# Pair searches moved up to the step of the key searches, and tile 2 started one step later, in a fused token-mixing, attention and product-key kernel

## The chip, the cores and the metric

The kernel runs on one core of a Trainium2 chip. The metric is the device time of one execution in microseconds (us). The kernel before took 1056.01 us, the median of three runs (1055.90 to 1056.55).

## The reference, cut to what matters

All in float32, 64 x 16 = 1024 token rows of 128 values, in 8 tiles of 128 rows.

```python
h = einsum('bg,egp->bep', x, weight * mask) + bias          # 64 x 5000 by 16 x 5000 x 128
h = h + attention(_layernorm(h))     # project, fast_ff, ffn, fast_ff: two delta-rule attentions, a feed-forward between
# the product-key layer, on q_tok = _layernorm(h):
qh = (q_tok @ Wq.T + bq).reshape(-1, H, 2, HALF)
s, idx = jax.lax.top_k(einsum('nhcf,hcef->nhce', qh, keys), K)        # key searches: 8 best of 128, 16 times a row
all_scores = (s[:, :, 0, :, None] + s[:, :, 1, None, :]).reshape(-1, H, K * K)
all_idx = (idx[:, :, 0, :, None] * E + idx[:, :, 1, None, :]).reshape(-1, H, K * K)
best_s, best_pos = jax.lax.top_k(all_scores, K)                        # pair tops: 8 best of 64 pairs, 8 times a row
indices = jnp.take_along_axis(all_idx, best_pos, axis=-1)              # pair numbers: 64 rows of the table for each token
vals = gelu(einsum('nd,nhkd->nhk', q_tok, w_down[indices])) * softmax(best_s)
out = einsum('nhk,nhkd->nd', vals, w_up[indices])
```

## The kernel before, in words

A first phase (to about 138 us) streams 118 MB of weights through a ring and multiplies them. Then the eight tiles run through a software pipeline. Each engine has its own instruction stream in program order, and each of ScalarE (ACT), VectorE (DVE) and TensorE (PE) has a function `step(f, m, t, c, d)` that works on up to five tiles at once:

- f: first attention of tile f (`project`, `maxima`, `scale_keys`, `move_scores` and so on, index 0), up to `add_first`.
- m: the feed-forward of tile m (`feed_in`, `end_feed`), then keys and queries of its second attention.
- t: the second attention of tile t (index 1) in the first half of the step, `add_second`, the norm, `product_queries`, and the key searches `key_tops(t, 0..3)` in the second half.
- c: what is chosen of tile c. Before the change this begins with `pair_tops(c)` (L686) and `pair_numbers(c)` (L708) in the first half of the step; the last instruction of the latter (L721) writes the numbers and increments `idx_ready`. Then `weights(c)`, and the dot products `dot(experts, c, 0..5)` of the gathered rows (L742), each followed in time by `gelu`, `gate`, `diagonals` and the matmuls `up(c, 0..2)`.
- d: the rest of tile d, `dot(late, d, 6)`, `dot(late, d, 7)`, `up(d, 3..7)` and `finish(d)`.

A tile's index moves by one from step to step: f, m, t, c and d are five successive tiles. Steps with a `None` fill and empty the pipeline. The order of the work is written out by hand; on each engine an instruction that waits holds up all that stand behind it.

GpSimd (POOL) has its own program, `gather(t, n)` (L277). It waits for `idx_ready` of tile t, copies the numbers (L283), and issues 64 indirect DMAs (L291), one for each of a row's 64 choices. The destination `ring` holds one tile, so before each quarter of a tile it also waits for `up_done` of the same quarter of the tile before. A dot of part p waits until the 8 gathers of that part have landed.

```python
step(0, None, None, None, None)
step(1, 0, None, None, None)
step(2, 1, 0, None, None)
step(3, 2, 1, 0, None)
with dve.Fori(2, TILES - 2) as t:
    step(t + 2, t + 1, t, t - 1, t - 2)
step(None, TILES - 1, TILES - 2, TILES - 3, TILES - 4)
step(None, None, TILES - 1, TILES - 2, TILES - 3)
```

I call the ten steps of the kernel before A, B, C, D (unrolled), E to H (four turns of the loop), I and J. Behind J stands a tail that chooses for the last tile and ends tiles 6 and 7. In the text "key searches" are `key_tops`, "pair work" is `pair_tops` and `pair_numbers` together, and "numbers of tile k" is the moment when L721 has written them.

Of the kernel before, what the change touches and what calls it, by code (L numbers as in the profile page):

```python
# [30 lines left out]
ALU = mybir.AluOpType  # L31
# [47 lines left out]
def build(nc, weight, x_t, mask, packed, bias, rows, fconst, iconst, table, h_dram, out):  # L79
    with ExitStack() as ctx:  # L80
# [223 lines left out]
        def _(act):  # L304
# [56 lines left out]
            def move(t, l, p, dst, n, width=P, halves=(0, 1)):  # L361

                for f in halves:
                    act.wait_ge(product[l][f], at(t, PRODUCTS, p))
                    nc.scalar.activation(dst[f][:, :, :], bank(SOLVE[f][n], 0, H // 2 * width),  # L365
                                         ACT.Copy).then_inc(moved_c[l][f], 1)
# [17 lines left out]
            def top_exp(t):  # L384
                act.wait_ge(top_shifted, t + 1)
                nc.scalar.activation(w_exp[:, :, :], shifted[:, :, :], ACT.Exp).then_inc(top_exped, 1)
# [14 lines left out]
            def step(f, m, t, c, d):  # L401
# [21 lines left out]
                    move(t, 1, P_T4T, t4t, 0)  # L423
                if f is not None:
                    move_norm(f, 1)
                if c is not None:
                    top_exp(c)
                if f is not None:
                    beta(f, 0)
                if t is not None:  # L430
# [35 lines left out]
                if f is not None:  # L466
                    move(f, 0, P_T8T, t8t, 0)
                    move(f, 0, P_Y, y, 1, D)
                if c is not None:
                    gelu(c, 1)  # L470
                if m is not None:
# [16 lines left out]

            step(0, None, None, None, None)
            step(1, 0, None, None, None)  # L490
            step(2, 1, 0, None, None)
            step(3, 2, 1, 0, None)
            with act.Fori(2, TILES - 2) as t:
                step(t + 2, t + 1, t, t - 1, t - 2)
            step(None, TILES - 1, TILES - 2, TILES - 3, TILES - 4)
            step(None, None, TILES - 1, TILES - 2, TILES - 3)
            top_exp(TILES - 1)
            for m in range(3, PARTS):
                if m == 6:
                    gelu(TILES - 2, 3)  # L500
# [11 lines left out]
        def _(dve):  # L512
# [158 lines left out]
            def key_tops(t, q):  # L671

                c, lo = q // 2, 4 * (q % 2)
                dve.wait_ge(scores_ready, at(t, 4, q + 1))
                hold()
                src = bank(SCORE_BANK[q])
                for i in range(4):
                    second.did(v.max(best[:, c, lo + i, :], src[:, P * i:P * (i + 1)]))
                second.settle(alone=True)
                for i in range(4):  # L680
                    last = v.max_index(besti[:, c, lo + i, :], best[:, c, lo + i, :], src[:, P * i:P * (i + 1)])
                    if i < 3:
                        second.did(last)
                last.then_inc(scores_used, 1)
# [39 lines left out]
            def weights(t):  # L724

                dve.wait_ge(top_exped, t + 1)
                chosen.did(v.tensor_reduce(w_sum[:, :], w_exp[:, :, :], AX.X, ALU.add))
                chosen.settle()
                chosen.did(v.reciprocal(w_rec[:, :], w_sum[:, :]))
                chosen.settle()  # L730
                chosen.did(v.scalar_tensor_tensor(w_now[:, :].rearrange("p (h k) -> p h k", h=H), w_exp[:, :, :], 0.5,
                                                  w_rec[:, :].unsqueeze(2).broadcast_to([P, H, K]),
                                                  ALU.mult, ALU.mult))
                chosen.settle()

            def dot(line, t, m):

# [61 lines left out]
            def step(f, m, t, c, d):  # L799


                for line, tile in ((first, f), (middle, m), (second, t), (chosen, c), (experts, c), (late, d)):
                    if tile is not None:
                        line.start(tile)
                layer_norms((middle, 2, xs_m) if m is not None else None,
                            (first, 0, tile_of(f)) if f is not None else None)
                if t is not None:
                    move_scores(t, 1)
                    move_outs(t, 1)
                if c is not None:  # L810
                    pair_tops(c)
                if t is not None:
                    move_masked(t, 1, P_A2, a2, 0, m2, halves=(0,))
                if m is not None:
# [7 lines left out]
                    end_feed(m)  # L822
                if f is not None:
                    layer_norms((first, 1, xs[:, :]))
                if c is not None:
                    pair_numbers(c)
                if t is not None:
                    move_masked(t, 1, P_A4, a4, 1, m4)
                if f is not None:
# [50 lines left out]
                if t is not None:  # L880
                    key_tops(t, 2)
                    key_tops(t, 3)
                if c is not None:
                    dot(experts, c, 2)
                    dot(experts, c, 3)
                    cube(experts, 1)
# [18 lines left out]

            step(0, None, None, None, None)
            step(1, 0, None, None, None)
            step(2, 1, 0, None, None)
            step(3, 2, 1, 0, None)
            with dve.Fori(2, TILES - 2) as t:  # L910
                step(t + 2, t + 1, t, t - 1, t - 2)
            step(None, TILES - 1, TILES - 2, TILES - 3, TILES - 4)
            step(None, None, TILES - 1, TILES - 2, TILES - 3)
            late.start(TILES - 2)
            experts.start(TILES - 1)
            chosen.start(TILES - 1)
            pair_tops(TILES - 1)
            pair_numbers(TILES - 1)
            dot(late, TILES - 2, 6)
            dot(late, TILES - 2, 7)  # L920
            cube(late, 3)
            gate(late, TILES - 2, 3)
            dve.wait_ge(val_ready, at(TILES - 2, CHUNKS, CHUNKS))
            weights(TILES - 1)
            hand_over_query()
            finish(TILES - 2)
            for c in range(CHUNKS - 1):
                dot(experts, TILES - 1, 2 * c)
# [13 lines left out]
        def _(pe):  # L942
# [318 lines left out]

            step(0, None, None, None, None)
            step(1, 0, None, None, None)
            step(2, 1, 0, None, None)
            step(3, 2, 1, 0, None)
            with pe.Fori(2, TILES - 2) as t:
                step(t + 2, t + 1, t, t - 1, t - 2)
            step(None, TILES - 1, TILES - 2, TILES - 3, TILES - 4)
            step(None, None, TILES - 1, TILES - 2, TILES - 3)
# [70 lines left out]
```

## Time and profile before

| what | value |
|---|---|
| median of 3 runs | 1056.01 us |
| the profiled execution | 1058.27 us, its span 1056.5 us |
| mean granted TensorE clock | 0.88 |
| busy share of the span | PE 72%, DVE 62%, POOL 47%, ACT 42% |
| gathers (L291) | 512, 964 ns each, 493.8 us in all |
| DMA | 118.66 MB, 112 GB/s over the span |

The span reaches from the first to the last instruction that was profiled, and 1.8 us of the execution lie outside it. Engines are busy for two thirds of the time at most, so the sums of busy time do not tell what ends last. That is read from the list of waits and from the timelines of POOL and DVE.

### The profile page before, as it was taken

To read this page: it belongs to the slowest core of one execution; us is meant where nothing else is said; L and a number is where in the kernel's file an instruction comes from. 1 tells how busy PE (TensorE), PEld (TensorE's weight loads), DVE (VectorE), ACT (ScalarE), POOL (GpSimd) and SP (SyncE) were. 2 spreads that over 40 slices of the span, in tenths; PEclk is the share of its full clock that TensorE was granted. 3 is DMA by queue.
4 is the path that set the end of the run, shared out by engine and by line. 5 is a ranking of instruction groups with operands and counts; after the bars stand their busy time and mean duration, and the time that the engine had idled before them with its cause. 6 is when DMAs were issued, how large, how long until landed. Compare 5 with 4: busy or idle time off the path is not lost.

```text
span 1056.5 us, 16623 instructions
## 1 busy us (share of the span) xinstructions
PE 763.1 (72%) x5048; PEld 615.3 (58%) x5048; DVE 652.4 (62%) x2877; ACT 446.0 (42%) x1540; POOL 495.9 (47%) x524
## 2 busy tenths in 40 slices
PE   3777739598888878896989799888977558515224
PEld 1111118386777768795878688677967457414214
DVE  3778743346567767785777677687776656534122
ACT  0000014345553655556476556635583453323123
POOL 0000000000002776677377657737776777777773
PEclk9999968789999998998899899988998869857667
DMA  9999840000000333333133323313333333333332
GB/s 344 370 373 373 294 149 2 0 1 2 1 2 21 105 105 92 86 108 100 50 105 107 90 60 107 104 51 100 107 106 86 107 106 100 108 102 102 105 105 60
DMA packets 55599, 118.66 MB, mean 112 GB/s; under 512 B 9056, under 2 KB 38376, under 8 KB 55144
## 3 DMA queue, kind: packets, MB, share of 16 engines
q0 software_dynamic: 24576, 67.14, 22.0%
q1 hardware_dynamic: 29976, 46.38, 12.6%
q10 hardware_dynamic: 976, 4.35, 1.1%
q8 instruction: 26, 0.43, 0.2%
q14 instruction: 45, 0.37, 0.1%
HBM read 116.78 MB, written 1.05 MB: 112 GB/s over the span
## 4 chain that ended last, share of the span: by engine, by line
POOL 35%; PE 19%; issue 15%; DVE 14%; DMA 11%; ACT 4%; DVEq 0%; POOLq 0%; SPq 0%; PEldq 0%; ACTq 0%; PEld 0%
POOL ring L291 35%; DMA ring<-weight 8%; PE ps L1022 8%; ACT eqk L342 2%; DVE ring L556 2%; DMA ring<-table,idx_now 2%; PE ps L1136 2%; DVE rs L597 1%; PE ps L961 1%; PE ps L1016 1%; DVE rs L600 1%; DVE mask_mem L742 1%; PE ps L984 1%; PE ps L987 1%; DVE u L650 1%
## 5 line engine op out<-in xcount | busy, mean ns | idle before, releaser
L291 POOL DMA_INDIRECT ring<-table,idx_now x512 | 493.8, 964 | 160.8 <-issue 152.7
L1136 PE MATMUL ps<-ring,mask_mem 128*128 128x128 f32 x1024 | 151.6, 311 | 123.2 <-ACT mask_mem L398 121.8
L1136 PEld LDWEIGHTS ps<-ring,mask_mem 128*128 128x128 f32 x1024 | 143.0, 224 | 130.0 <-ACT mask_mem L398 109.4
L742 DVE SCALAR_TENSOR_TENSOR mask_mem<-ring,q_now 128x128 f32<-128x128 f32 x512 | 114.1, 287 | 125.1 <-DMA ring<-table,idx_now 124.9
L283 POOL COPY idx_now<-idx_all 128x64 uint32 (+1 forms) x8 | 1.9, 236 | 385.9 <-DVE idx_all L721 385.6
L398 ACT ACTIVATE mask_mem<-fc_sb,val 128x128 f32<-128x128 f32 x512 | 155.4, 405 | 9.1 <-DVE val L760 7.5
L556 DVE TENSOR_TENSOR ring<-ring,mask_mem 128x1024 f32<-128x1024 f32 x78 | 90.9, 1221 | 24.3 <-DMA ring<-weight 24.3
L961 PE MATMUL ps<-ring,x_mem 128*64 128x512 f32 x312 | 87.0, 649 | 25.7 <-DVE ring L556 23.1
L342 ACT ACTIVATE eqk<-ps,nmax 128x64 f32<-128x64 f32 x256 | 76.4, 342 | 12.2 <-DVE nmax L609 12.2
L961 PEld LDWEIGHTS ps<-ring,x_mem 128*64 128x64 f32 x312 | 17.1, 141 | 96.3 <-DVE ring L556 92.6
L365 ACT ACTIVATE t<-ps 128x512 f32<-128x512 f32 x64 | 37.2, 596 | 83.1 <-PE ps L1022 53.4
L390 ACT ACTIVATE th<-g_ 128x16 f32<-128x16 f32 (+1 forms) x33 | 7.2, 219 | 152.6 <-DVE g_ L752 152.5
L662 DVE COPY_PREDICATED a<-ic_sb,ps 128x512 f32<-128x512 int32 x64 | 45.6, 729 | 40.2 <-PE ps L1022 38.3
L1022 PE MATMUL ps<-t,u_raw 128*128 128x128 f32 x512 | 66.1, 284 | 2.0 <-ACT t L365 2.0
L1022 PEld LDWEIGHTS ps<-t,u_raw 128*128 128x128 f32 x512 | 62.7, 200 | 4.1 <-ACT t L365 4.1
L1022 PEld LDWEIGHTS ps<-rhs_v,t8t 128*128 128x128 f32 x512 | 60.2, 191 | 3.4 <-issue 1.9
L1022 PE MATMUL ps<-rhs_v,t8t 128*128 128x64 f32 x512 | 62.1, 274 | 0.0
L342 ACT ACTIVATION_READ_ACCUMULATOR eqk<-ps,nmax 128x1 f32 x256 | 60.1, 235 | 0.0
L317 ACT ACT_TABLE_LOAD x1 | 1.3, 1283 | 129.7 <-PEq L967 129.7
L609 DVE TENSOR_REDUCE nmax<-ps 128x8 f32<-128x512 f32 x32 | 22.1, 689 | 34.7 <-PE ps L992 25.9
L742 DVE DVE_READ_ACCUMULATOR mask_mem<-ring,q_now 128x1 f32 x512 | 41.6, 81 | 0.0
L365 ACT ACTIVATE t8t<-ps 128x512 f32<-128x512 f32 x32 | 19.1, 597 | 48.8 <-PE ps L1022 48.8
(139 smaller groups left out, 1393.7 us busy)
## 6 DMA issues: line engine op xcount, KB each, us to landing
ring<-weight SPq DMA_DIRECT2D x26, 1536.0 KB, 12.2
ring<-table,idx_now POOLq DMA_INDIRECT x512, 2.8
mats<-packed ACTq DMA_DIRECT2D x1, 2820.0 KB, 9.4
mask_mem<-mask SPq DMA_DIRECT2D x1, 2496.0 KB
x_mem<-x_t SPq DMA_DIRECT2D x1, 1248.0 KB
mats<-packed ACTq DMA_DIRECT2D x1, 845.0 KB, 7.4
h_dram<-h_cols SPq DMA_DIRECT2D x2, 256.0 KB, 3.2
h_tok<-h_dram SPq DMA_DIRECT2D x1, 512.0 KB, 4.0
```

The costliest lines, as they stand in the source:

```text
L291: pool.indirect_dma_start(out=rows_got[:, s, :], out_offset=None, in_=table, in_offset=bass.IndirectOffsetOnAxis(ap=idx_now[:, n, s:s + 1] ...
L342: nc.scalar.activation(eqk[:, j, :], bank((KB, QB)[n], D * h, D * (h + 1)), ACT.Exp, bias=nmax[:, j:j + 1], accum_out=esum[:, j:j + 1]).th ...
L365: nc.scalar.activation(dst[f][:, :, :], bank(SOLVE[f][n], 0, H // 2 * width), ACT.Copy).then_inc(moved_c[l][f], 1)
L398: last = nc.scalar.activation(diag[:, m % 2, k, :], ident, ACT.Copy, scale=val[:, s:s + 1])
L556: v.tensor_tensor(w, w, m.unsqueeze(1).broadcast_to([P, S // 2, P]), ALU.mult).then_inc(masked, 1)
L597: line.did(v.scalar_tensor_tensor(rs2, rs, var2, rs, ALU.mult, ALU.mult))
L609: v.tensor_reduce(nmax[:, j:j + H], bank((KB, QB)[n]).rearrange("p (j d) -> p j d", d=D), AX.X, ALU.max, negate=True).then_inc(nmax_ready[ ...
L662: v.copy_predicated(dst[f][:, :, :], masks(m), four(f, n)).then_inc(moved_v[l][f], 1)
L742: line.did(v.scalar_tensor_tensor(prod[:, k, :], rows_got[:, s, 0:P], 1.0, q_now[:, :], ALU.mult, ALU.mult, accum_out=xd[:, s - CS * c:s - ...
L961: last = nc.tensor.matmul(summed(half, j), x_mem[:, B * c:B * (c + 1)], w[:, S // 4 * j:S // 4 * (j + 1), k, :], start=False, stop=(c == G ...
L1022: last = mm(bank(SOLVE[g][n], w * i, w * (i + 1)), lhs[:, i, :], rhs[:, i, :], start=True, stop=True)
L1136: last = mm(bank(UP, 0, P), diag[:, m % 2, k, :], rows_got[:, s, P:2 * P], start=(s == 0), stop=(s == SLOTS - 1))
```

## The change

Three things change. `pair_tops` and `pair_numbers` work on tile t instead of c and stand directly behind `key_tops(t, 3)` on DVE, so the numbers of a tile come one step earlier (with `top_exp` on ACT, behind the moves of `P_Y` of the first attention). The tail loses both. And the list of steps is another one: tile 2's first attention begins one step later, so there are six unrolled steps ahead of the loop in place of four, and the loop turns three times in place of four: eleven steps in all.

```diff
@@ act, step
-                if c is not None:
-                    top_exp(c)
...
                     move(f, 0, P_Y, y, 1, D)
+                if t is not None:
+                    top_exp(t)
                 if c is not None:
                     gelu(c, 1)
@@ act, dve and pe, the list of steps (act shown)
             step(1, 0, None, None, None)
-            step(2, 1, 0, None, None)
-            step(3, 2, 1, 0, None)
-            with act.Fori(2, TILES - 2) as t:
+            step(None, 1, 0, None, None)
+            step(2, None, 1, 0, None)
+            step(3, 2, None, None, 0)
+            step(4, 3, 2, 1, None)
+            with act.Fori(3, TILES - 2) as t:
                 step(t + 2, t + 1, t, t - 1, t - 2)
             step(None, TILES - 1, TILES - 2, TILES - 3, TILES - 4)
             step(None, None, TILES - 1, TILES - 2, TILES - 3)
-            top_exp(TILES - 1)
@@ dve, weights
-                chosen.did(v.tensor_reduce(w_sum[:, :], w_exp[:, :, :], AX.X, ALU.add))
-                chosen.settle()
+                experts.did(v.tensor_reduce(w_sum[:, :], w_exp[:, :, :], AX.X, ALU.add))
+                experts.settle()
...
@@ dve, step
-                for line, tile in ((first, f), (middle, m), (second, t), (chosen, c), (experts, c), (late, d)):
+                for line, tile in ((first, f), (middle, m), (second, t), (chosen, t), (experts, c), (late, d)):
...
                     move_outs(t, 1)
-                if c is not None:
-                    pair_tops(c)
                 if t is not None:
                     move_masked(t, 1, P_A2, a2, 0, m2, halves=(0,))
...
                     layer_norms((first, 1, xs[:, :]))
-                if c is not None:
-                    pair_numbers(c)
                 if t is not None:
                     move_masked(t, 1, P_A4, a4, 1, m4)
...
                     key_tops(t, 2)
                     key_tops(t, 3)
+                    pair_tops(t)
+                    pair_numbers(t)
                 if c is not None:
                     dot(experts, c, 2)
                     dot(experts, c, 3)
@@ dve, tail
             experts.start(TILES - 1)
-            chosen.start(TILES - 1)
-            pair_tops(TILES - 1)
-            pair_numbers(TILES - 1)
...
             dve.wait_ge(val_ready, at(TILES - 2, CHUNKS, CHUNKS))
+            hand_over_query()
             weights(TILES - 1)
-            hand_over_query()
```

Steps A and B stay. I call the nine that follow C' = (-,1,0,-,-), D' = (2,-,1,0,-), E' = (3,2,-,-,0), F' = (4,3,2,1,-), G', H', I' (the loop, t = 3, 4, 5), J' = (-,7,6,5,4) and K' = (-,-,7,6,5).

DVE in the first half of a full step of the kernel before (from the masks of the second attention to the second mask pair; `mask_mem<-best` to `posf<-pos` is `pair_tops`):

```order
L656 TENSOR_TENSOR s_m<-ps,fc_sb 128x512 x2
L688 TENSOR_TENSOR mask_mem<-best 128x512
L691 CAST bestf<-besti 128x128
L694 MAX top<-mask_mem 128x8 x8
L696 TENSOR_TENSOR shifted<-top 128x64
L699 MAX_INDEX topi<-top,mask_mem 128x8 x8
L702 TENSOR_SCALAR pos<-topi 128x64
L703 TENSOR_SCALAR pos<-topi 128x64
L705 CAST posf<-pos 128x128
L662 COPY_PREDICATED a_0<-ic_sb,ps 128x512
```

In the changed kernel `COPY_PREDICATED a_0` follows `s_m` directly there, and the eight rows between them have gone to the second half.

DVE in the second half of the changed kernel's full step, from the end of the pair work on (`idx_all` are the numbers, L743 the dots, `rhs_v` is `add_right` of the first attention, for which TensorE's last solve waits, `nmax` the maxima of tile m):

```order
L717 TENSOR_TENSOR mask_mem<-mask_mem,bestf 128x512
L720 TENSOR_REDUCE half_i<-mask_mem 128x64
L722 SCALAR_TENSOR_TENSOR idx_all<-half_i 128x64
L743 SCALAR_TENSOR_TENSOR mask_mem,xd<-ring,q_now 128x128 x16
L749 TENSOR_TENSOR g_<-xd 128x16
L751 TENSOR_SCALAR g_<-g_ 128x16
L753 TENSOR_TENSOR g_<-g_,xd 128x16
L669 TENSOR_TENSOR rhs_v<-ps,rhs_v 128x256 x2
L758 SCALAR_TENSOR_TENSOR g_<-th,xd 128x16
L761 TENSOR_TENSOR val<-g_,w_now 128x16
L610 TENSOR_REDUCE nmax<-ps 128x8 x2
```

Before, the same dots stood directly behind the key searches; now all of the pair work stands ahead of them, of `add_right` and of the maxima.

DVE in the second half of the added step E' (between the masks of tile 3's first attention, where a full step has its key searches):

```order
L657 TENSOR_TENSOR s_m<-ps,fc_sb 128x512 x2
L663 COPY_PREDICATED a_0<-ic_sb,ps 128x512
L663 COPY_PREDICATED a_1<-ic_sb,ps 128x512
L867 TENSOR_TENSOR res<-mask_mem,h_tok 128x128
L770 TENSOR_TENSOR h_tok<-ps,h_tok 128x128
L663 COPY_PREDICATED a_0<-ic_sb,ps 128x512
L663 COPY_PREDICATED a_1<-ic_sb,ps 128x512
```

No key search and no pair work stands in this step: it makes no numbers.

## Rows read from the trace of the kernel before

**Rows 1.** Whom POOL waited for (us in total, times, longest us):
```profile
POOL idx_now L283 <- DVE idx_all L721: 385.6, 6, 335.1
```
**Rows 2.** Timeline of POOL: first gather of tiles 0, 5, 7 (start, us, ...):
```profile
336.74 1.11 POOL L291 DMA_INDIRECT ring<-table,idx_now  x1 [0.90 <-POOL idx_now L283]
...
798.24 0.97 POOL L291 DMA_INDIRECT ring<-table,idx_now  x1 [0.91 <-POOL idx_now L283]
...
962.73 0.97 POOL L291 DMA_INDIRECT ring<-table,idx_now  x1 [0.91 <-POOL idx_now L283]
```
**Rows 3.** Timeline of DVE, starts of steps B, C, D, E, F, G and I:
```profile
187.44 0.29 DVE L791 TENSOR_TENSOR mask_mem<-xs,ps 128x128 f32<-128x128 f32 x1 [4.49 <-PE ps L1098]
...
243.42 0.29 DVE L791 TENSOR_TENSOR mask_mem<-xs,ps 128x128 f32<-128x128 f32 x1 [0.77 <-PE ps L1098]
...
312.85 0.29 DVE L791 TENSOR_TENSOR mask_mem<-xs,ps 128x128 f32<-128x128 f32 x1 [0.77 <-PE ps L1098]
...
402.86 0.29 DVE L581 BATCH_NORM_STATS2 stats<-mask_mem 128x6 f32<-128x128 f32 x1
...
495.68 0.29 DVE L581 BATCH_NORM_STATS2 stats<-mask_mem 128x6 f32<-128x128 f32 x1 [3.37 <-issue]
...
498.16 0.22 DVE L587 TENSOR_SCALAR var<-mv 128x1 f32<-128x1 f32 x2 [1.64 <-issue]
...
590.73 0.29 DVE L581 BATCH_NORM_STATS2 stats<-mask_mem 128x6 f32<-128x128 f32 x1 [3.69 <-issue]
...
778.65 0.29 DVE L581 BATCH_NORM_STATS2 stats<-mask_mem 128x6 f32<-128x128 f32 x1
```
**Rows 4.** Timeline of DVE, end of step F, from its last key search:
```profile
567.00 0.29 DVE L681 FIND_INDEX8 besti<-best,ps 128x8 uint32<-128x128 f32 x1
...
575.46 0.69 DVE L609 TENSOR_REDUCE nmax<-ps 128x8 f32<-128x512 f32 x1 [2.25 <-PE ps L992]
...
583.90 0.29 DVE L742 SCALAR_TENSOR_TENSOR mask_mem<-ring,q_now 128x128 f32<-128x128 f32 x1 [2.88 <-DMA ring<-table,idx_now]
```
**Rows 5.** Timeline of DVE, step F: first and last of both pair functions:
```profile
504.98 0.68 DVE L688 TENSOR_TENSOR mask_mem<-best 128x512 f32<-128x512 f32 x1
...
509.20 0.23 DVE L705 CAST posf<-pos 128x128 f32<-128x128 uint32 x1
...
515.22 0.68 DVE L712 TENSOR_TENSOR mask_mem<-posf,fc_sb 128x512 f32<-128x512 f32 x1
...
519.67 0.23 DVE L721 SCALAR_TENSOR_TENSOR idx_all<-half_i 128x64 f32 x1
```
**Rows 6.** Windows: stretch, length, busy PE, PEld, DVE, ACT, POOL, clock, DMA:
```profile
504.80:519.40 14.60, 14.59 (x117) 14.35 (x115) 12.76 (x54) 6.23 (x17) 2.46 (x3) 0.89 0.10 29
```
**Rows 7.** Windows, end of step D, just behind a wait of PE (columns as above):
```profile
392.00:399.00 7.00, 5.79 (x26) 5.67 (x27) 2.06 (x5) 2.37 (x4) 5.22 (x6) 0.51 0.39 112
```
**Rows 8.** Timeline of DVE, marks in steps A, C, D and I:
```profile
164.67 0.73 DVE L649 COPY_PREDICATED t2t<-ic_sb,ps 128x512 f32<-128x512 int32 x1 [3.61 <-ACT u_raw L365]
...
276.70 0.29 DVE L779 TENSOR_TENSOR h_tok<-res,ps 128x128 f32<-128x128 f32 x1 [2.50 <-PE ps L1098]
...
350.06 0.29 DVE L779 TENSOR_TENSOR h_tok<-res,ps 128x128 f32<-128x128 f32 x1 [2.43 <-PE ps L1098]
...
376.65 0.29 DVE L681 FIND_INDEX8 besti<-best,ps 128x8 uint32<-128x128 f32 x1
...
399.70 0.29 DVE L742 SCALAR_TENSOR_TENSOR mask_mem<-ring,q_now 128x128 f32<-128x128 f32 x1 [5.60 <-DMA ring<-table,idx_now]
...
832.87 0.29 DVE L681 FIND_INDEX8 besti<-best,ps 128x8 uint32<-128x128 f32 x1
```
**Rows 9.** Page, groups of instructions: all 64 parts of the matmuls `up`, 16 records each:
```profile
L1136 PE MATMUL ps<-ring,mask_mem 128*128 128x128 f32 x1024 | 151.6, 311 | 123.2 <-ACT mask_mem L398 121.8
```
**Rows 10.** Windows beside gathers, DVE busy and DVE nearly idle:
```profile
545.90:560.00 14.10, 13.35 (x119) 12.79 (x118) 10.90 (x67) 10.69 (x34) 10.75 (x12) 1.00 0.37 108
...
1010.00:1024.00 14.00, 5.32 (x32) 5.12 (x32) 1.80 (x16) 2.42 (x9) 10.62 (x12) 0.74 0.36 106
```

More of the change, by code:

```diff
@@ L726, in weights @@
                 dve.wait_ge(top_exped, t + 1)
-                chosen.did(v.tensor_reduce(w_sum[:, :], w_exp[:, :, :], AX.X, ALU.add))
-                chosen.settle()
-                chosen.did(v.reciprocal(w_rec[:, :], w_sum[:, :]))
-                chosen.settle()
-                chosen.did(v.scalar_tensor_tensor(w_now[:, :].rearrange("p (h k) -> p h k", h=H), w_exp[:, :, :], 0.5,
+                experts.did(v.tensor_reduce(w_sum[:, :], w_exp[:, :, :], AX.X, ALU.add))
+                experts.settle()
+                experts.did(v.reciprocal(w_rec[:, :], w_sum[:, :]))
+                experts.settle()
+                experts.did(v.scalar_tensor_tensor(w_now[:, :].rearrange("p (h k) -> p h k", h=H), w_exp[:, :, :], 0.5,
                                                   w_rec[:, :].unsqueeze(2).broadcast_to([P, H, K]),
                                                   ALU.mult, ALU.mult))
-                chosen.settle()
+                experts.settle()
             def dot(line, t, m):
@@ L907, in _ @@
             step(1, 0, None, None, None)
-            step(2, 1, 0, None, None)
-            step(3, 2, 1, 0, None)
-            with dve.Fori(2, TILES - 2) as t:
+            step(None, 1, 0, None, None)
+            step(2, None, 1, 0, None)
+            step(3, 2, None, None, 0)
+            step(4, 3, 2, 1, None)
+            with dve.Fori(3, TILES - 2) as t:
                 step(t + 2, t + 1, t, t - 1, t - 2)
@@ L1263, in _ @@
             step(1, 0, None, None, None)
-            step(2, 1, 0, None, None)
-            step(3, 2, 1, 0, None)
-            with pe.Fori(2, TILES - 2) as t:
+            step(None, 1, 0, None, None)
+            step(2, None, 1, 0, None)
+            step(3, 2, None, None, 0)
+            step(4, 3, 2, 1, None)
+            with pe.Fori(3, TILES - 2) as t:
                 step(t + 2, t + 1, t, t - 1, t - 2)
```

## The prediction

> **What bounds the kernel now.** I read four views. First, whom POOL waited for: it stood 385.6 us before copies of numbers, 335.1 of them for tile 0, so 50.5 us in between the other tiles [rows 1]. Second, POOL's timeline: from tile 5 to tile 7 the first gathers are 164.5 us apart, 82.2 a tile, back to back; but from tile 0 to tile 5 it is 461.5 us, 92.3 a tile [rows 2]. The reader is to see that POOL sets the pace from tile 5 on, and not before. The end then hangs on one number: the span ends 258.3 us behind the first gather of tile 5 (1056.5 - 798.24). Third, the starts of DVE's steps: 95 us for a loop step (495.68 to 590.73), with a gap of 3.4 to 3.7 at the branch back and of 1.6 behind it, and no such gap where the loop is entered (402.86) or left (778.65) [rows 3]. Fourth, DVE at the end of step F: one wait for a gather, 2.88 us [rows 4]. So the loop is a cycle (numbers, 48 gathers, last dot, next step, numbers), but only 2.9 us of it is slack that faster gathers can give back. Without gathers a step would still take 92.2.
>
> **The pair work.** In step F it runs from 504.98 to 509.43 and from 515.22 to 519.90: 4.45 + 4.68 = 9.1 us of DVE [rows 5]. Where it stands now it costs almost nothing: beside it PE is busy 14.59 of 14.60 us [rows 6], and what DVE does next waits for PE's queue. Taking it out there gives a loop step nothing. Where it goes, DVE is what others wait for: from the last key search (567.29) to the maxima of 575.46 it has one wait, 2.25 us for PE's `queries`, which stand on PE behind the last solve of the first attention, and this waits for `add_right` [rows 4]. The pair work now stands ahead of `add_right`, so this wait moves along and isn't filled. Queued behind it on DVE are the dots, `add_right`, both maxima, the scalings (for which PE's turns and ACT's exponentials wait), `add_first`, dot 5. The full 9.1 us land on the step.
>
> PE now stands idle for some 9 us there. Behind a wait of PE the granted clock was 0.51 over 7 us, the level of 1.2 GHz [rows 7]. The last solve and `queries` fill about 3 us at 2.4 GHz, so this adds 0 to 3, and ACT's move of the turned queries, now ahead of the last `gelu`, 0 to 1. I take 1.8, the middle.
>
> From the last key search to the next step it is 23.4 us (567.29 to 590.73); less the branch gap 3.7 and the gather wait 2.9, 16.8; with 1.8, **18.6** behind the pair work.
>
> **The steps, one after the other** (in us from the span's start; A and B stay, so C' starts at 243.4):
>
> - C': C without tile 2. A first attention alone takes 22.8 from its first mask to its end (164.67 to 187.44) [rows 3, 8]; C needs 33.3 to `add_second`, because tile 2 is woven in. C' reaches it at 270.9 (first mask 247.2, + 22.8, + 0.9 for the feed-forward). Then norm, queries and four key searches, by C's distances without tile 2's masks and solves, to 290.4, and 9.1: **numbers of tile 0 at 299.5**, where it was 335.5. C' ends at 306.5, by the last scalings of tile 1.
> - D': D took 90.0, less 9.6 in three waits for gathers, the largest 5.60 [rows 3, 8], because tile 0 is gathered from 301 on. No tile m, -6; the pair work leaves the first half, where it held up PE's `A2` product (37.2 in D against 33.3 in C to `add_second`), -3.9, and comes back, +9.1: 79.6. Numbers of tile 1 at 372, before the gathers of tile 0 end (301 + 81 = 382). D' ends at 386.
> - E', the added step: its two attentions and feed-forward are those of B, 56.0 [rows 3]. It adds five `up` of 2.4 us on PE (151.6 / 64) [rows 9] with their diagonals on ACT, two dots and `finish`. Bounds: 0 if all lie in B's waits, 12 if the five `up` come in full on the path. I take 6.5: `up` 3 to 5 lie mostly in waits for the norms, 6 and 7 stand on PE ahead of the first attention's blocks. **62.5**, to 448.5. It makes no numbers.
> - F': 33.3 to `add_second` as in C, then 26.9 to the last key search as in D (350.06 to 376.94) [rows 8], 9.1: numbers of tile 2 at 517.8. End 536.4.
> - G': F's 71.6 from start to last key search (495.68 to 567.29), less 1.6 as the loop is entered without gaps; + 9.1: tile 3 at 615.5, end 634.1.
> - H': + 3.4 for the branch, + 71.6 + 9.1: tile 4 at 718.2, end 736.8. I' likewise: **numbers of tile 5 at 820.9**.
>
> Its first gather starts 1.2 later, at 822.1, against 798.24: **+23.9**. Here both ends of the ledger show: POOL starts 36 us earlier and loses 60, because tile 1's gathers are done by 463 and tile 2's numbers exist at 518 only.
>
> **From there POOL sets the pace again**, if tiles 6 and 7 are in time. J' is I (54.5 from 778.65 to its last key search, gather waits counted in [rows 3, 8]): tile 6 at 820.9 + 18.6 + 54.5 + 9.1 = 903.1, when tile 5's gathers end at 903; it should be some us earlier, since the waits in I go. K' is shorter than J': tile 7 by 985.3 at the latest, POOL free at 986.5. The branches back number two in place of three, which is in the sum. The ring's waits for `up` don't bite: the nearest (tile 6's second quarter, needed at 923) comes 3 us ahead. The tail loses pair work that lay beside gathers: 0.
>
> Span 1056.5 + 23.9 = 1080.4; execution 1058.27 + 23.9 = 1082.2. The median of the runs is 2.3 below the profiled execution, so I give 1056.0 + 23.9 = **1080**. A measurement of this kernel can tell 0.2% (2.1 us) from no change.
>
> **The port of POOL, a rule against the change.** The pair work of tiles 6 and 7 now lies beside gathers that set the end. Rows: 12 gathers took 10.75 us while DVE was busy 10.90 of 14.1 (dots and other two-operand work), and 12 took 10.62 where it was busy 1.80 of 14.0 [rows 10]: 0.01 us each, so my term is 0. The Trainium skill, "SBUF — State Buffer", on the shared port pair, says that a DVE instruction with two SBUF inputs shuts out a GpSimd instruction that reads SBUF for its whole length. By that rule the five such instructions of each tile's pair work would hold POOL up (rival 2); the rows speak against it.
>
> **Rivals.**
>
> 1. *The pair work is absorbed* (faster). Five copies outside tile 5's own chain (C', D', F', G', H') are worth 45.5, and the slow clock of three tails 5.4. If the waits behind it (2.25 for `queries`, and those of the next step's norms and diagonals) soak them up in full, tile 5 starts at 771 and the end is 1029; it decides at 23.9 of these 50.9, 4.8 us a step. For: DVE is busy 62% of the span only. Against: from the last key search on DVE waits 2.25 us only, for something that itself waits for DVE. Chance 0.10, with times from 1029 to 1053. In its extreme POOL would run without a pause from tile 0: 301 + 7 x 82.2 + 93.8 = 970; tile 2's numbers would have to be there at 465, during E', and nothing in the order allows it: 0.02 of these.
> 2. *POOL is shut out by DVE's pair work*: 2 tiles x 5 instructions x 0.69 (two of them in [rows 5]) = 6.9: 1087. Chance 0.04.
> 3. *The slow clock spreads*: with 9 us of idle a step PE is at 1.2 GHz for 7 us more each time [rows 7], and the turns and the next step's `up` and `turn_norm` join the path: + 3 to 4 in each of F', G', H', and J' late for tile 6: + 12, 1092. Chance 0.12.
> 4. *Nothing to measure*: E' takes its lower bound of 56 (-6.5), the clock costs nothing (-5.4) and a quarter of the pair work is absorbed (-12): 1056. Chance 0.04.
> 5. The forecast: 0.70, from 1068 to 1092 by itself (E' 56 to 68.5, three tails of 0 to 4, C' and D' together +-4, not all at one end).
>
> Faster 0.12 (rival 1 and some of 4), same 0.03, slower 0.85. The range is 1064 to 1094: own bounds of the forecast, rivals 2 and 3.
>
> **What would show it right or wrong.** POOL: first gather of tile 0 near 301, tile 1 near 383 back to back, then a wait of about 54 us for tile 2's numbers, waits of 14 to 21 before tiles 3, 4 and 5, none before 6 and 7. DVE: loop steps of 101 to 103 us where they took 95, no waits for gathers in D' to J'; E' of about 62. PE: a wait of 9 us for `rhs_v` in every step with a first attention and key searches. It is wrong if tile 5's first gather is at or before 798, if the loop steps stay at 95, or if POOL waits between tiles 5 and 7.

## The result and the profile after

The change makes the kernel **slower by 2.3%**: 1081.32 us (median of 4 runs, 1078.45 to 1082.86) against 1056.28 (1055.9 to 1057.35), a ratio of 1.0232 with a 95% interval of 1.0208 to 1.0256. The profiled execution took 1082.86 us, its span is 1081.1. Forecast were 1080 and a span of 1080.4.

First POOL, whom it waited for (us in total, times, longest us):

```profile
POOL idx_now L283 <- DVE idx_all L722: 358.0, 2, 300.3
POOL ring L291 <- issue: 152.9, 491, 1.1
POOL ring L291 <- PE ps L1134: 54.3, 10, 11.5
```

The first line answers to [rows 1]: tile 0's numbers come 35 us earlier, and only one other tile is waited for, tile 2. The third is new. L1134 is `up`: POOL stands 54.3 us inside a tile's gathers, since a quarter of the ring comes free when `up` of the tile before has read it. (Before it was 0.6 us.) POOL's timeline shows where (start, us, ..., in brackets the idle time before and what ended it):

```profile
521.93 0.34 POOL L283 COPY idx_now<-idx_all 128x64 uint32 x1 [57.69 <-DVE idx_all L722]
...
643.89 0.94 POOL L291 DMA_INDIRECT ring<-table,idx_now  x1 [4.66 <-PE ps L1134]
...
695.29 0.94 POOL L291 DMA_INDIRECT ring<-table,idx_now  x1 [11.53 <-PE ps L1134]
716.48 0.35 POOL L283 COPY idx_now<-idx_all 128x64 uint32 x1 [0.34 <-DMA ring<-table,idx_now]
...
816.71 1.06 POOL L291 DMA_INDIRECT ring<-table,idx_now  x1 [0.91 <-POOL idx_now L283]
...
841.94 0.95 POOL L291 DMA_INDIRECT ring<-table,idx_now  x1 [5.39 <-PE ps L1134]
...
883.21 0.95 POOL L291 DMA_INDIRECT ring<-table,idx_now  x1 [1.31 <-PE ps L1134]
...
905.67 0.97 POOL L291 DMA_INDIRECT ring<-table,idx_now  x1 [0.92 <-POOL idx_now L283]
...
987.51 0.97 POOL L291 DMA_INDIRECT ring<-table,idx_now  x1 [0.91 <-POOL idx_now L283]
```

A tile's second quarter waits about 5 us, its last one up to 11.5, and the next copy then comes right behind the last landing (716.48). Against [rows 2], tile 5's first gather is 18.5 us later (816.71 against 798.24), from tile 5 to tile 7 it is 170.8 us in place of 164.5, +6.3, and the rest is 0.2 shorter (93.6 against 93.8): 24.6, the difference of the spans.

DVE, the end of step H' (answers to [rows 4, 5]): last key search, first pair instruction, numbers, second maxima, start of I':

```profile
706.31 0.29 DVE L682 FIND_INDEX8 besti<-best,ps 128x8 uint32<-128x128 f32 x1
...
706.51 0.67 DVE L689 TENSOR_TENSOR mask_mem<-best 128x512 f32<-128x512 f32 x1
...
715.67 0.23 DVE L722 SCALAR_TENSOR_TENSOR idx_all<-half_i 128x64 f32 x1
...
726.18 0.69 DVE L610 TENSOR_REDUCE nmax<-ps 128x8 f32<-128x512 f32 x1 [4.34 <-PE ps L990]
...
739.01 0.29 DVE L582 BATCH_NORM_STATS2 stats<-mask_mem 128x6 f32<-128x128 f32 x1 [3.17 <-issue]
```

PE at the same place, the last solve and `queries`:

```profile
720.65 3.68 PE L1020 MATMUL ps<-rhs_v,t8t 128*128 128x64 f32 x16 [8.56 <-DVE rhs_v L669]
724.12 2.02 PE L990 MATMUL ps<-mats,mask_mem 128*128 128x512 f32 x2
```

The pair work takes its 9.3 us (706.60 to 715.90), PE waits 8.56 us meanwhile, runs the last solve in 3.68 us, and the wait for `queries` didn't shrink from 2.25 but grew to 4.34. Two windows of after (10 us in the end of step G', 7 at the start of H'), then one of before at the start of F (length, busy PE, PEld, DVE, ACT, POOL, clock, DMA share, GB/s):

```profile
620.10:630.10 10.00, 7.91 (x37) 6.07 (x38) 5.53 (x35) 4.97 (x31) 7.56 (x9) 0.50 0.35 100
...
640.10:647.10 7.00, 3.67 (x25) 2.94 (x26) 6.45 (x29) 4.47 (x15) 2.60 (x3) 1.00 0.14 42
```
```profile
495.70:502.70 7.00, 4.37 (x18) 3.71 (x18) 4.87 (x27) 2.60 (x9) 5.18 (x6) 0.50 0.39 111
```

The half clock is not new: before it stood at the start of steps F to H and once more, for 3.4 us, just ahead of `add_second`; now it stands at the end, and the whole first half of G' to I' runs at full clock.

### The profile page after: what moved, and what is told of

The parts are those of the page before. It is cut to its first block and busy times, and to the rows that moved or that the text cites. A ratio compares the mean times of both kernels' runs of the same rounds, so it can differ in the third digit from the quotient of the medians.

```text
span 1081.1 us, 16410 instructions
## 1 busy us (share of the span) xinstructions
PE 774.8 (72%) x5048; PEld 619.3 (57%) x5048; DVE 657.8 (61%) x2877; ACT 447.4 (41%) x1540; POOL 493.0 (46%) x524
## 5 line engine op out<-in xcount | busy, mean ns | idle before, releaser
L1134 PE MATMUL ps<-ring,mask_mem 128*128 128x128 f32 x1024 | 146.1, 303 | 90.2 <-ACT mask_mem L398 89.5
L1134 PEld LDWEIGHTS ps<-ring,mask_mem 128*128 128x128 f32 x1024 | 137.4, 216 | 97.9 <-ACT mask_mem L398 78.8
L743 DVE SCALAR_TENSOR_TENSOR mask_mem<-ring,q_now 128x128 f32<-128x128 f32 x512 | 114.6, 286 | 54.9 <-DMA ring<-table,idx_now 54.3
L1020 PE MATMUL ps<-rhs_v,t8t 128*128 128x64 f32 x512 | 71.0, 298 | 44.1 <-DVE rhs_v L669 44.1
L1020 PEld LDWEIGHTS ps<-rhs_v,t8t 128*128 128x128 f32 x512 | 68.0, 213 | 48.5 <-DVE rhs_v L669 47.6
L959 PEld LDWEIGHTS ps<-ring,x_mem 128*64 128x64 f32 x312 | 17.1, 141 | 96.3 <-DVE ring L557 92.6
L1020 PE MATMUL ps<-t,u_raw 128*128 128x128 f32 x512 | 63.8, 278 | 2.0 <-ACT t L365 2.0
L1020 PEld LDWEIGHTS ps<-t,u_raw 128*128 128x128 f32 x512 | 60.1, 193 | 4.4 <-ACT t L365 4.4
L743 DVE DVE_READ_ACCUMULATOR mask_mem<-ring,q_now 128x1 f32 x512 | 40.7, 79 | 0.0
L1014 PE MATMUL ps<-ekc_t,h_cols 128*128 128x256 f32 x128 | 37.4, 444 | 3.5 <-ACT ekc_t L353 3.5
```

The costliest lines, as they stand in the source:

```text
L743: line.did(v.scalar_tensor_tensor(prod[:, k, :], rows_got[:, s, 0:P], 1.0, q_now[:, :], ALU.mult, ALU.mult, accum_out=xd[:, s - CS * c:s - ...
L959: last = nc.tensor.matmul(summed(half, j), x_mem[:, B * c:B * (c + 1)], w[:, S // 4 * j:S // 4 * (j + 1), k, :], start=False, stop=(c == G ...
L1014: last = mm(bank(SOLVE[g][n], 2 * P * i, 2 * P * (i + 1)), ek_t[:, pair, :], rhs[:, pair, :, :].rearrange("p f q -> p (f q)"), start=True, ...
L1020: last = mm(bank(SOLVE[g][n], w * i, w * (i + 1)), lhs[:, i, :], rhs[:, i, :], start=True, stop=True)
L1134: last = mm(bank(UP, 0, P), diag[:, m % 2, k, :], rows_got[:, s, P:2 * P], start=(s == 0), stop=(s == SLOTS - 1))
```

## The experiments

Each was timed beside runs of the kernel before on its own chip (medians 1055.2 to 1056.7); ratios are against those. Line numbers differ by a few from kernel to kernel.

**1. The pair work alone** (the list of steps of before, on ACT, DVE and PE):

```diff
-            step(None, 1, 0, None, None)
-            step(2, None, 1, 0, None)
-            step(3, 2, None, None, 0)
-            step(4, 3, 2, 1, None)
-            with dve.Fori(3, TILES - 2) as t:
+            step(2, 1, 0, None, None)
+            step(3, 2, 1, 0, None)
+            with dve.Fori(2, TILES - 2) as t:
```

> The changed kernel with the list of steps of the kernel before (C = (2,1,0,-,-), D = (3,2,1,0,-), loop from 2): the pair work alone is moved. My theory (the pair work costs a step of the chain about 7 us, the added step costs the rest): last key search of C at 301.4, numbers of tile 0 at 310.5 (335.5 before), loop steps of 98.9 us as in the changed kernel (95 before), numbers of tile 5 near 782, that is 15 us earlier than before; POOL then loses about 7 us inside tile 5's gathers waiting for `up`, so the end is near 1048 us, 8 us faster than before. Rival (the pair work behind the key searches is itself the loss, the added step is free): the end is no earlier than before, 1056 or more.

Measured 1050.32 us, ratio 0.9943 (0.9923 to 0.9963): **0.6% faster than before**, little but clear of the noise. Numbers of tile 0 at 309.7, first gather of tile 5 at 785.0, loop steps of 98.7 to 98.9. POOL's waits:

```profile
POOL idx_now L283 <- DVE idx_all L720: 309.3, 1, 309.3
...
POOL ring L291 <- PE ps L1130: 69.7, 12, 11.5
```

After tile 0 POOL never waits for numbers; it waits 69.7 us for `up`. Inside tile 5 this is 7.0 of the 13.2 us that the earlier start gave.

**2. The list of steps alone** (the kernel before with the lines of experiment 1 the other way round).

> The kernel before with the changed list of steps alone; the pair work stays in the next step's first half. My theory (an added step without numbers costs about 60 us and gets back only what C and D become shorter): numbers of tile 0 near 320, of tile 1 near 470 (425.2 before, so +45), loop steps of 95 as before, the end near 1101 us (1095 to 1108). Rival (the added step is mostly hidden, because POOL gathers tile 0 beside it): at most 1080.

Measured 1097.11 us, ratio 1.0389 (1.0353 to 1.0425). Numbers of tile 0 at 320.6, of tile 1 at 470.8. The new list of steps, with its added step, is the loss: +41 us, and alone it is worse than the whole change, because without the pair work behind the searches tile 1 has no numbers ahead of the added step. The parts don't add up (-6 and +41 against +25): in the new list the moved pair work gives 16, in the old one 6.

**3. The pair work behind `add_right`:**

```diff
                 if t is not None:
                     key_tops(t, 2)
                     key_tops(t, 3)
-                    pair_tops(t)
-                    pair_numbers(t)
...
                 if f is not None:
                     add_right(f, 0)
+                if t is not None:
+                    pair_tops(t)
+                    pair_numbers(t)
```

(and `top_exp(t)` on ACT behind `beta`.)

> The changed kernel with the pair work one place later on DVE, behind `add_right` of the first attention instead of ahead of it and of two dots (ScalarE's exponential of the tops behind `beta`). My theory (the pair work costs its full 9.1 us only because the wait for `queries` moves along with it): PE's wait for `rhs_v` of 8.6 us shrinks to under 1, DVE's wait for `queries` of 4.3 us is gone, loop steps of 94.5 in place of 98.9, numbers 4.4 us later within their step; end near 1068 us. Rival (what costs is DVE's own time, wherever it stands): loop steps stay at 98 to 99, and with numbers 4.4 later the end is 1082 to 1086.

Measured 1071.48 us, ratio 1.0138 (1.0105 to 1.0171), 10 us under the changed kernel. The end fits my number, its reason doesn't. The waits for `rhs_v` and `queries` are gone, but the loop steps are 98.9 and 98.0, not 94.5. PE's timeline shows where it went:

```profile
703.68 1.08 PE L992 MATMUL ps<-mats,mask_mem 128*128 128x512 f32 x2
...
714.72 1.98 PE L1089 MATMUL ps<-s_m,y 128*64 128x128 f32 x16 [9.97 <-ACT y L365]
```

PE now waits 10 us one product later, and the half clock came with it: the stretch from the last key search to the end of the step (without the gap at the branch) is 27.1 in place of 29.2, but the next first half takes 1.4 to 3.0 more. F' starts 9.1 us earlier (443.4 against 452.5), since D' and E' are shorter, and I' 12.4, but numbers come 4.8 to 8.0 us later within their step. The span is 10.5 shorter: 4.5 are the earlier first gather of tile 5 (812.2), and 6.5 are tile 5's waits for `up`, which are gone because numbers come later within the step (from tile 5 to tile 6 it is 82.5 us again, 89.0 in the changed kernel); behind tile 6 it loses 0.5.

**4. PE kept busy in the wait** (results unused, a free PSUM bank):

```diff
+                if f is not None and m is not None and t is not None:
+                    for _ in range(7):
+                        mm(bank(SOLVE[0][1]), normed_t[3], mat("slow1", 0, H * D), start=True, stop=True)
                 if f is not None:
                     solve_last(f, 0)
```

> The changed kernel with seven matmuls of 512 columns on PE, into a PSUM bank that is free there, in the wait for `add_right` (steps F', G', H', I'); their results are not used. My theory (the last solve and `queries` run at the lower clock level because PE stood idle 8.6 us, and this is 2.1 us of each step): granted clock there at the full level, the last solve 1.96 us in place of 3.68, DVE's wait for `queries` 2.25 in place of 4.34, loop steps of 96.8, three of them ahead of tile 5: end 6 us earlier, near 1075. Rival (the clock has no part in it, or the padding delays what is behind it): steps of 98.9 or more, end 1081 or more.

Measured 1073.23 us, ratio 1.0177 (1.0145 to 1.021): 8 us under the changed kernel. The windows in step H' (the wait, then the last solve and what follows) and PE's row:

```profile
703.00:714.00 11.00, 8.71 (x27) 4.03 (x26) 10.44 (x56) 0.11 (x1) 7.62 (x10) 1.00 0.30 88
714.00:721.00 7.00, 4.59 (x38) 3.39 (x38) 5.05 (x27) 5.68 (x37) 5.48 (x6) 1.00 0.36 102
```
```profile
714.26 2.00 PE L1020 MATMUL ps<-rhs_v,t8t 128*128 128x64 f32 x16 [2.55 <-DVE rhs_v L669]
```

Clock 1.00, the last solve 2.00 us, DVE's wait for `queries` 1.76, steps of 97.7 and 96.2. In G' the half clock still comes, behind the filled wait (0.51 in the 7 us from 617.9); there the wait for `queries` is 3.35 and the step's end only 1.0 us shorter, against 2.1 to 2.4 in F', H' and I'. So the clock's share of a step's end is about 2 us, and it is the pause that causes it.

**5. The pair work split** (old list of steps): `pair_tops` stays, `add_right` directly behind it, `pair_numbers` behind both maxima, dot 4 behind the scalings.

```diff
                     pair_tops(t)
-                    pair_numbers(t)
-                if c is not None:
-                    dot(experts, c, 2)
-                    dot(experts, c, 3)
-                    cube(experts, 1)
                 if f is not None:
                     add_right(f, 0)
                 if c is not None:
+                    dot(experts, c, 2)
+                    dot(experts, c, 3)
+                    cube(experts, 1)
                     gate(experts, c, 1)
                 if m is not None:
                     maxima(m, 1, 0)
                     maxima(m, 1, 1)
-                if c is not None:
-                    dot(experts, c, 4)
+                if t is not None:
+                    pair_numbers(t)
```

> The old list of steps, `pair_tops` behind the key searches, `add_right` of the first attention right behind it, then dots 2 and 3, both maxima, and only then `pair_numbers`, beside ScalarE's exponentials; dot 4 behind the scalings. My theory (pair work costs nothing where DVE would wait for PE or ScalarE, and its whole length elsewhere): PE waits under 2 us for `rhs_v`, from the last key search to the end of the step 24 to 25 us in place of 29.3, loop steps of 93.5 to 94.5; numbers 7 us later within their step, so that POOL waits for numbers again and hardly for `up`; numbers of tile 5 near 765, end near 1026 us (1020 to 1034). Rival (DVE's time is what the step costs, wherever the pair work stands): loop steps of 98 or more, numbers 7 later, end at 1050 to 1057.

Measured 1045.18 us, ratio 0.9894 (0.9869 to 0.992), outside my range; numbers of tile 5 came at 784.4, not near 765. The end of a step is near what I expected, 24.5 or 25.5 us from the last key search to the last gate (29.2 in the changed kernel). Yet two loop steps are 98.9 and 99.5. Windows of before's kind at the start of step G, and DVE's first wait there:

```profile
601.00:608.00 7.00, 5.13 (x25) 4.04 (x26) 6.45 (x30) 3.31 (x11) 5.18 (x7) 0.57 0.35 99
608.00:615.00 7.00, 7.00 (x47) 7.00 (x46) 2.37 (x5) 4.17 (x14) 5.29 (x6) 0.70 0.39 112
```
```profile
612.05 0.74 DVE L661 COPY_PREDICATED a<-ic_sb,ps 128x512 f32<-128x512 int32 x1 [3.50 <-PE ps L1015]
```

The half clock is back at the step's start, where it was in the kernel before, and `add_second` ends 40.3 us behind the start instead of 36.4. In step H, where the clock there was 0.76 and 1.00, it is 36.5. The mechanism held in part for the step's end: 4.7 us come back there, but before the change it was 16.9 without the wait for the gather, so split the pair work is cheaper and not free. What I left out is that the clock then falls at the next pause.

**6. With the third key search earlier**, into DVE's wait of 3.3 us:

```diff
+                if t is not None:
+                    key_tops(t, 2)
                 if f is not None:
                     move_masked(f, 0, P_A4, a4, 1, m4)
                 if t is not None:
-                    key_tops(t, 2)
                     key_tops(t, 3)
```

> The kernel of e5_pair_split_old_list with the third key search ahead of the move of `A4` in place of behind it. My theory (DVE waits 3.3 us for PE there, and the search takes 2.1): another 2.1 us off each of five steps, end 8 to 10 us ahead of e5_pair_split_old_list, near 1017. Rival (POOL's ring binds: its last quarter waits for the last `up` of the tile before, which doesn't move): POOL's waits for `up` come back and the end moves by under 3 us.

Measured **1026.89 us, ratio 0.9729 (0.9705 to 0.9753): 2.7% faster than before, the best here**, and 18 us under experiment 5, not 8 to 10. DVE's wait ahead of the move of `A4` shrank from 3.31 us as expected:

```profile
552.98 0.74 DVE L661 COPY_PREDICATED a<-ic_sb,ps 128x512 f32<-128x512 int32 x1 [1.25 <-PE ps L1016]
```

From the start of C to that of I it is 533.3 us in place of 547.0. Of these 13.7 us, 12.2 lie between `add_second` and the last key search, where the edit is: 2.0 a step, as expected. First halves and ends together differ by 1.5 only, but not step by step: `add_second` is 36.5 us behind the start in F and 40.2 in H, where it was 40.3 and 36.5, as the clock fell elsewhere. Another 5 us were there before C began, where the edit changes nothing (see the last section). The medians are as far apart as the two traces, so whether these 5 us come with the kernel or with the one execution stays open.

**7. Experiment 1 with the filling of experiment 4.**

> The kernel of e1_pair_alone with the seven filling matmuls of e4_pe_kept_busy in the wait for `add_right`. My theory: 2.5 us off each of the five steps from C to G, as e4 took off the steps of the changed kernel, end near 1038 (1035 to 1041). Rival (e4's gain belonged to the changed list of steps): 1047 to 1053.

Measured 1043.97 us, ratio 0.9885 (0.986 to 0.991): 6 us better than experiment 1, half of what I expected. The first halves of steps became up to 3 us longer (`add_second` 39.4 us behind the start of F, 36.4 in experiment 1), since the clock fell there.

**8. The fourth `up` earlier:** `diagonals(c, 3)` and `up(c, 3)` at the end of a step, the former ahead of `gelu(c, 2)`, in place of `diagonals(d, 3)` and `up(d, 3)` at the start of the next.

> The changed kernel with the fourth `up` of a tile (and its diagonals) at the end of the step that makes its values, ahead of the next step in place of in it. It frees the ring's second quarter some 5 us earlier. My theory (the last quarter then waits instead, since it needs the eighth `up`, which stays: 883.2 us in tile 5): POOL's waits of about 5 us for `up` at the second quarter are gone, those at the last quarter grow by as much, end at 1080 to 1082. Rival (the second quarter's wait is what tile 5 loses): end 5 us earlier, 1076.

Measured 1094.64 us, ratio 1.0365 (1.034 to 1.039). The ring did what I expected: the wait at the second quarter fell to 2.7 or 3.0 us, that at the last rose from 11.5 to 16.1. But the end says nothing on it, because the edit brought a cost of its own. The diagonals stand ahead of a tanh for which DVE waits at the end of the step:

```profile
743.27 0.17 DVE L758 SCALAR_TENSOR_TENSOR g_<-th,xd 128x16 f32<-128x16 f32 x1 [3.08 <-ACT th L390]
```

**9. Experiment 6 with filling** of two matmuls ahead of `queries` and of `outputs`, two ahead of and one behind `up(d, 3)`.

> The kernel of e6_split_and_search_early with filling matmuls of 512 columns on PE where it stands idle: two ahead of `queries` and two ahead of `outputs` of the first attention at the end of a step, two ahead of and one behind the fourth `up` at a step's start (only in steps with all tiles there). My theory (a pause of PE of 2 to 3.5 us is enough for the lower clock level behind it, wherever in the step it stands, and the step then pays 2 to 5 us): granted clock of 1.00 from 20 us ahead of a step's start to 14 behind it (0.7 and 0.6 to 0.8 in e6), loop steps of 90.5 to 92 in place of 93.1 to 94.3, end near 1017 us (1012 to 1021). Rival (the filling only moves the pause on, as in e7_pair_alone_busy): within 3 us of e6, 1024 to 1030.

Measured 1027.31 us, ratio 0.9731 (0.9707 to 0.9755): the same as experiment 6. The clock is 1.00 through the end of a step (0.66 to 0.72 in experiment 6), but that is worth at most 0.4 us there, and at a step's start it still falls, with the third filling in place (start of G, at 589.6):

```profile
589.60:596.60 7.00, 4.58 (x26) 3.13 (x27) 6.47 (x29) 3.88 (x13) 5.27 (x6) 0.98 0.39 114
596.60:603.60 7.00, 7.00 (x51) 7.00 (x50) 2.60 (x6) 4.06 (x13) 5.38 (x6) 0.78 0.36 102
```

The first halves of F, G and H together are nearly as long as in experiment 6, 114.1 us to `add_second` against 114.8.

**10. The kernel before with the filling at a step's start alone.**

> The kernel before with the filling at a step's start alone (two matmuls ahead of, one behind the fourth `up`). Its granted clock was 0.50 and 0.61 in the first 14 us of step F, and `add_second` ended 41.4 us behind the step's start, against 36.4 in the changed kernel, where the clock is 1.00 there. My theory (the clock, not the pair work, made the first half longer): clock 1.00, `add_second` 38 to 39 us behind the start in F, G and H, numbers 22.3 us behind the start in place of 24.2, loop steps of 93 in place of 95, end 5 to 7 us earlier, near 1050. Rival (the pair work stood in the way of PE's `A2` product in the loop too, 3 us a step, as the prediction had it for D): clock 1.00, but `add_second` stays at 41 and the end at 1055 to 1057.

Measured 1057.17 us, ratio 1.0013 (0.9997 to 1.0029): no difference. Here too the low stretch only moved on (0.95 and 0.57 where it was 0.50 and 0.61), so for F to H it decides nothing. In step E the clock was 1.00 in both windows, and `add_second` still ends 38.7 us behind the start. But a second low stretch stands further on, just ahead of `add_second`, in E to H of both kernels:

```profile
436.50:440.00 3.50, 3.21 (x22) 2.91 (x23) 3.30 (x22) 1.62 (x5) 2.88 (x3) 0.51 0.39 109
```
```profile
441.45 0.29 DVE L779 TENSOR_TENSOR h_tok<-res,ps 128x128 f32 x1 [1.48 <-PE ps L1098]
```

Steps that have only this low stretch in their first half, and no pair work there, need 38.0 us (G' of experiment 3) and 37.8 (E of experiment 11), with the same kind of wait (1.43 and 1.23); at full clock it is 36.4. So the pair work is worth 0.7 to 0.9 us of E's 38.7, and the low stretch 1.4 to 1.6.

**11. Experiment 1 with the third key search earlier** (the diff of experiment 6).

> The kernel of e1_pair_alone with the third key search ahead of the move of `A4`, nothing else: it tells whose the gain of e6_split_and_search_early is. My theory (DVE waits 3.3 us for PE there, the search takes 2.1, and what is behind it in the step moves up by that): steps of 96.8 in place of 98.9 from C on, first gather of tile 5 near 774 in place of 785.0 (then set by the last `up` of tile 4 and not by the numbers), end near 1039 us (1035 to 1043). Rival (the gain of e6 needs the split pair work, because here the ring's last quarter binds): 1047 or more.

Measured 1046.04 us, ratio 0.9914 (0.9892 to 0.9937), between my range and the rival's. From C to I it is 554.5 us against 560.3 in experiment 1: 5.8 where six searches would be worth 12.6. The rest went into the first halves (`add_second` 37.6 to 39.4 us behind the start, 36.4 in experiment 1), with the clock at 0.76 to 0.84 there. Between `add_second` and the last key search it gained 9.3 us here and 12.2 in experiment 6. Against experiment 1 the split alone was worth 5 us, the search alone 4 and both together 23; why they are worth so much more together, and why the clock falls differently, stays open.

**12. The kernel before with the third key search earlier.**

> The kernel before with the third key search ahead of the move of `A4`, nothing else. My theory (in the kernel before the loop is bound by numbers, 48 gathers, dot 5 and the next step's start, so that a faster second half only makes the wait for the gather longer): DVE's wait for the gather at dot 5 grows from 2.9 to about 5 us, loop steps stay at 95, end 1054 to 1056. Rival (DVE's and PE's chain binds before as it does after): steps of 93, end near 1046.

Measured 1055.14 us, ratio 0.9995 (0.9979 to 1.0011): no difference, steps of 92.6, 95.0 and 94.5. The kernel before is indeed not bound by that chain in its loop. In steps E and F the wait for the gather did not grow (1.89 and 2.31 us, where it was 3.76 and 2.88), and that for `queries` did (3.04 for 2.25), so there part of the search's gain is lost on PE. In G and H it grew as I wrote, from 2.5 and 2.6 to 5.0 and 5.1 us:

```profile
677.69 0.29 DVE L742 SCALAR_TENSOR_TENSOR mask_mem<-ring,q_now 128x128 f32<-128x128 f32 x1 [5.01 <-DMA ring<-table,idx_now]
```

These two steps show one thing more. The pair work stands in their first half as before, but the second low stretch of the clock is not there, and `add_second` ends 38.9 and 39.3 us behind the start in place of 41.8.

## Why the prediction was right, and where only in sum

1. **The added step.** 61.9 us (390.3 to 452.2) against 62.5. With the pair work where it was the new list costs 41 us at the end (experiment 2), with the pair work moved 31 (1081.3 against 1050.3 in experiment 1): it is the loss.
2. **The pair work lands in full.** From the last key search on, a step's end grew as forecast and by 1.3 us more: behind the pair work it is 19.9 where I had 18.6. I had put 1.8 on top of 16.8 for the half clock; in all it is 3.1. Filling the pause took 2.1 to 2.4 off a step's end (experiment 4), and what the rest is stays open. Experiment 3 shows that the place behind `add_right` isn't free either as long as it is one piece, experiment 5 that in two pieces the end is 24.5 us in place of 29.2.
3. **The start of a step** was priced wrong. From the start to `add_second` it was 41.4 us in F, and I took that over for G' (less 1.6), H' and I'; in H' it is 36.4. Of the 5.1 us between them, 1.6 are the gap behind the branch [rows 3]. It stands in every step behind a branch back of the four kernels with the pair work in the first half (before, experiments 2, 10 and 12) and in none of the others; why, is not shown. Most of the other 3.5 is the clock: at half for 13.7 us at F's start and for 3.4 ahead of `add_second`, nowhere in H'. Experiment 12 has the pair work and the gap in G and H as before, but not the second low stretch, and is 2.9 and 2.5 us shorter. The pair work itself is worth 0.7 to 0.9, by comparison of steps with the same low stretch (experiment 10). Whether its place also brings the low stretches on is open: they come without it as well (experiments 3, 5, 7 and 11), and the second one stays away with it in experiment 12. So "Taking it out there gives a loop step nothing" was nearly right of the pair work and wrong of the step, because neither the gap nor the place of the slow clock was asked about. Loop steps took 98.9 us, not 101 to 103, and tile 5's numbers came at 814.9, not 820.9.
4. **C' and D'.** Numbers at 300.7 and 373.7 against 299.5 and 372. D' ended at 390.3, not 386; its last solve, too, took 3.68 us behind a pause of 10.2. The 3.9 us for the pair work in D's first half are borne out: with it moved and nothing else, D needs 33.3 us to `add_second` in place of 37.2 (experiment 1).
5. **A sentence that failed**: "The ring's waits for `up` don't bite". I had looked at tiles 6 and 7 only. In the loop a tile's last quarter needs the eighth `up` of the tile before, which PE reaches 56 us behind the next step's start (541.3 to 596.8); 16 gathers and the copy later POOL is where the numbers would have let it be anyway. So in tiles 2 to 4 the wait costs little; in tile 5 it costs 7.0, and 6.3 of that reach the end.
6. **The sum** was good to 1 us by luck, because points 3 and 5, -5.4 at tile 5 and +6.3 behind it, cancel. It wasn't known that well.
7. **The rivals.** Absorption (1) is refuted: PE's waits of 8.6. POOL shut out by DVE (2): beside the pair work of tiles 6 and 7 four gathers of 14 took 1.14 to 1.34 us, the others 0.95, together 1.1 us in place of 6.9. All four overlap pair work with two SBUF inputs, but others that do took 0.95 too; the rule of the Trainium skill, "SBUF — State Buffer", on the shared port ("Who interferes with whom"), is not borne out at that size. The spreading clock (3) did not come: behind the tail the start of the step was at 1.00.

## What to carry to other kernels

Ask of work that is moved up not only what it delays, but whether its result can be used earlier: here a ring in POOL's way turned half of a 13 us lead into another wait. Of long work on an engine that others wait for, cut pieces of the length of its own waits and put them there: with the pair work in one piece a step's end was 29.2 us, in two pieces 24.5, and in the old list, with one search moved as well, the kernel was 2.7% faster than before. And a warm-up step that makes no numbers is dear, however much it unloads its neighbours: here the list with it cost 31 to 41 us.

## What the runs showed of the hardware

The granted clock of TensorE falls to half behind a pause of PE (0.50 behind the 8.56 us in G' and H', 1.00 in H' once they were filled), and a stretch at half clock is easier to move than to remove: take its pause away, and the clock falls at the next one (experiments 3, 5, 7, 9 and 10). Its mean changes little (0.880 before, 0.867 after, 0.882 in experiment 6), but where it falls is worth 2 us at a step's end and up to 4 in its first half (36.5 against 40.3 us in experiment 5). Filling matmuls gained 8 us in the longest pause (experiment 4), 6 in the same one of experiment 1, and nothing in pauses of 2 to 3.5 us.

It also falls differently in code that is the same. Step B, identical in all kernels, took 52.8 us in the profiled execution of experiment 6 and 56.0 in that of the kernel before. Two windows of each, from 16 us behind its start (the first fence is experiment 6):

```profile
203.50:211.50 8.00, 5.03 (x17) 2.32 (x15) 4.18 (x11) 6.17 (x36) 0.00 (x0) 0.84 0.00 0
211.50:219.50 8.00, 7.70 (x48) 6.63 (x49) 6.82 (x20) 4.50 (x8) 0.00 (x0) 1.00 0.01 2
```
```profile
203.80:211.80 8.00, 5.54 (x15) 2.40 (x13) 3.61 (x10) 5.63 (x35) 0.00 (x0) 0.71 0.00 0
211.80:219.80 8.00, 7.47 (x28) 6.30 (x29) 6.22 (x19) 3.95 (x8) 0.00 (x0) 0.62 0.00 0
```

So when two traces differ by 3 us, the difference is read from the steps that the edit touches, not from the ends.
